# A partition's five rows of a unit side by side in two tables of sums, and a wait for each unit's loads

## The chip, the cores and the metric

The kernel runs on one core of one Trainium2 chip. The metric is the device time of one execution in microseconds (us); lower is better. Three runs of the kernel before took 2320.47, 2320.89 and 2321.14 us: the median is 2320.89 us.

## What is computed

One graph-transformer layer over N = 6250 nodes of C = 256 features: a layer norm, a weighted neighbour sum over 100,000 edges plus a polynomial linear attention, and then a mixture of experts with its own layer norms. Only the last part meets the change:

```python
x = x + gnn(xn, edge_weight, src, dst) + mix(xn, ...)
z = layernorm(x)
# L0_ffn: 16 experts, each token to its best 2
gate_logits = z @ gate_w + gate_b
topk_vals, topk_idx = top_k(gate_logits, 2)
topk_w = softmax(topk_vals)
moe = sum_k topk_w[k] * expert[topk_idx[k]](z)
y = z + moe
x = x + (y - mean(y)) / sqrt(var(y) + 1e-5) * gamma + beta
```

## The kernel before, in words

The 6250 nodes are padded to NK = 49 tiles of 128 tokens. A *unit* is U = 5 tiles (640 tokens); there are NU = 10 units, the last with 4 tiles (`unit_tiles(u)`). The five engines run their own programs (blocks `sync`, `gpsimd`, `scalar`, `vector`, `tensor`) and meet at semaphores. The DMA queue that matters here is SP's.

The program goes through five stages: the edges are sorted by destination; keys are collected while edges are summed; queries are answered while the other edges are summed; the *gate stage* (per unit: layer norm, logits, the two best experts, places); the *expert stage* (113 tiles of 128 slots, each for one expert); and the *last stage*, which puts everything together.

Two tables in device memory, `sum_dram[0]` and `sum_dram[1]`, collect the mixture's sums, a row of 256 f32 (1 KB) for a token. How they are used:

- At the start SP fills `sum_dram[1]` with zeros (line 594, ten stores of 640 KB, for which table and source are plain runs of 5 KB).
- In the gate stage SP stores the normalized tokens z of each unit into `sum_dram[0]` (lines 645-646) from the buffer `zt5[u % 3]`, whose rows in a partition are 1040 bytes apart. ScalarE may write into that buffer again three units later (line 1027). SP issues two loads of expert weights for every unit ahead of that (line 642).
- A token carries its row number with it: `tokU` (line 713, made once by GpSimd) holds the number of row j of partition p inside a unit, and VectorE adds the unit's start (line 1599, `idcol`) and puts it into column C of the token's row (line 1605). GpSimd scatters those rows into the experts' lists (line 804).
- In the expert stage GpSimd adds the weighted result of tile t to `sum_dram[t % 2]` with an indirect DMA whose row numbers are that column (line 824, indices `idxy`). Before tile t's it waits for that of tile t - 2 (line 823).
- In the last stage SP waits until all those DMAs have landed (lines 677-684). Then it loads for each unit its part of both tables, into `zc[u]` and `z1[u]` (line 688): 20 loads, 18 of 640 KB. A row of 1 KB goes to its own place in a partition, and the five rows of a partition lie 128 rows apart in the table. After the first two loads it loads `gamma_b`, one row of 1 KB copied to all 128 partitions (line 691). After all 20 it stores the finished units (line 695).

For unit u of the last stage, VectorE adds the two parts and takes mean and variance of each row (`combine_front`, lines 1626, 1160, 1164); ScalarE takes the root (line 1097); VectorE makes scale and offset (`scales`, lines 1563, 1564); ScalarE normalizes the rows (`combine_rows`, line 1104); GpSimd multiplies by gamma (line 834); VectorE adds x (`combine_out`, line 1634); SP stores. VectorE's order is written out (lines 1747-1753): front(0), scales(0), front(1), scales(1), then front(u), out(u - 2), scales(u).

The loads of units 2i and 2i + 1 count on one semaphore, `s_zl[i]`, 16 for each load; `combine_front` waits until it is 64 (line 1625).

Of the kernel before, what the change touches and what calls it, by code (L numbers as in the profile page):

```python
# [20 lines left out]
P = 128  # L21
N = 6250
E = 100000
C = 256
# [46 lines left out]
U = 5  # L71
NU = NT // U
# [8 lines left out]
def unit_tiles(u):  # L81

    return min(U, NK - u * U)
# [61 lines left out]
def program(nc, x, srcT, dstT, wT, wqkvT, bqkv, wprojT, bproj, temp, gate_w, gate_b, w1, b1T, w2, b2,  # L145
            gamma, beta, out):
    with ExitStack() as ctx:
        def sb(name, shape, dt=F32):
            return ctx.enter_context(nc.sbuf_tensor(name, shape, dt))

        def sem(name):
            return ctx.enter_context(nc.semaphore(name))

        def sems(name, n):
            return [sem(f"{name}{i}") for i in range(n)]
# [14 lines left out]
        sum_dram = [nc.dram_tensor(f"sum_dram{k}", [NP + P, C], F32).ap() for k in range(2)]  # L170
# [16 lines left out]
        tokU = sb("tokU", [P, U])  # L187
# [190 lines left out]
        zt5 = [mid[:, o:o + U * ZW].rearrange("p (u c) -> p u c", u=U) for o in (2528, 3828, 0)]  # L378
# [145 lines left out]
        s_zst = sems("s_zst", 3)  # L524
# [27 lines left out]
        f_meta = sem("f_meta")  # L552
        s_ysc = sems("s_ysc", 4)
        s_xb = sem("s_xb")
        s_zl = sems("s_zl", NU // 2)
        s_cst = sem("s_cst")
        s_crt = sem("s_crt")
        s_csc = sem("s_csc")
# [12 lines left out]
            ADDS.append(ADDS[-1] + sums(what, i))  # L571

        block = ctx.enter_context(nc.Block())

        @block.sync
        def _(sp):
# [51 lines left out]
            def load_w(m, e):  # L628
                if m == 1:
                    sp.dma_start(w1s[:, e], w1[e].rearrange("(c p) f -> p c f", p=P)).then_inc(s_w, 16)  # L630
                else:
                    sp.dma_start(w2s[:, e], w2[e].rearrange("(c p) f -> p c f", p=P)).then_inc(s_w, 16)
# [7 lines left out]
            for u in range(NU):  # L640
                for m, e in pieces[per * u:per * (u + 1)]:
                    load_w(m, e)
                n = unit_tiles(u)
                sp.wait_ge(s_z, u * U + n)
                sp.dma_start(sum_dram[0][u * U * P:(u * U + n) * P, :].rearrange("(u p) c -> p u c", p=P),
                             zt5[u % 3][:, 0:n, 0:C]).then_inc(s_zst[u % 3], 16)
            sp.wait_ge(s_dz, 4)
            sp.wait_ge(s_tab, 1)
            with sp.Fori(0, X // 2) as e:
# [35 lines left out]
            for u in range(NU):  # L685
                n = unit_tiles(u)
                for k, a in ((0, zc[u]), (1, z1[u])):
                    sp.dma_start(a[:, 0:n, :], sum_dram[k][u * U * P:(u * U + n) * P, :].rearrange("(u p) c -> p u c", p=P)
                                 ).then_inc(s_zl[u // 2], 16)
                if u == 0:  # L690
                    sp.dma_start(gamma_b, gamma.partition_broadcast(P)).then_inc(s_gb, 16)
            for u in range(NU):
                sp.wait_ge(s_fo, u + 1)
                n = unit_tiles(u)
# [4 lines left out]
        def _(pool):  # L699
            n = [0]  # L700

            def done(ins):
                n[0] += 1
                ins.then_inc(s_const, 1)
# [5 lines left out]
                                        channel_multiplier=cm))  # L710

            done(pool.memset(eps[:], EPS_LN))
            done(pool.iota(tokU[:], [[P, U]], base=0, channel_multiplier=1, allow_small_or_imprecise_dtypes=True))
            pool.memset(zero, 0.0).then_inc(s_zero, 1)
            done(pool.memset(ident[:], 0.0))
            done(pool.memset(upper[:], 1.0))
# [35 lines left out]
            for m, end in enumerate(BEND):  # L752
                k = m % 2
# [77 lines left out]
            for u in range(NU):  # L831
                pool.wait_ge(s_fn, u + 1)
                n = unit_tiles(u)
# [278 lines left out]
        def _(v):  # L1112


            n = [0]
            base = [0]
# [15 lines left out]
            def link(ins):  # L1132

                mark(ins)
                join()
# [21 lines left out]
            def row_stats(row, u, n=U):  # L1157

                for j in range(n):
                    mark(v.bn_stats(st[:, j, :], row(j)))  # L1160
                join()
                v.sem_inc(s_here, 1)
                for j in range(n):
                    mark(v.bn_aggr(flat(mv[:, ds(u * U + j, 1), :]), st[:, j, :]))
                join()
# [456 lines left out]
            def combine_front(u):  # L1622

                n = unit_tiles(u)
                v.wait_ge(s_zl[u // 2], 64)
                link(v.tensor_tensor(zc[u][:, 0:n, :], zc[u][:, 0:n, :], z1[u][:, 0:n, :], ALU.add))
                row_stats(lambda j: zc[u][:, j, :], u, n)
                v.sem_inc(s_cst, 1)
# [118 lines left out]
            for u in range(NU + 2):  # L1747
                if u < NU:
                    combine_front(u)
                if u >= 2:  # L1750
                    combine_out(u - 2)
                if u < NU:
                    scales(u, s_crt, s_csc)
# [411 lines left out]
```

## Time and profile before

| what | us |
|---|---|
| median of 3 runs without profile | 2320.89 |
| lowest and highest of them | 2320.47, 2321.14 |
| profiled execution: span from first to last instruction | 2504.8 |
| of it: gate stage, start of the first z store to the last z store (line 645) | 1732.8 to 1880.1 |
| of it: expert stage, first to last accumulating DMA issued (line 824) | 1944.8 to 2409.5 |
| of it: last stage, from SP's first load (line 688) to the end | 2413.5 to 2504.8 |

The profile gives no other time for the profiled execution than its span, and that is 183.9 us longer than the median of the runs without profile (the ratio is 1.079). All times of day below are of the profiled execution, counted from its first instruction. Views used: the page's head; the waits (who waited for whom, in total, how often, longest); the timeline (instructions in order of time); one line's instructions with the time from issue to landing of its DMAs; a table of stretches with the busy time of each engine, DMA share and rate; and the chain that ended last.

### The profile page before, as it was taken

What the parts mean: (1) busy time and instruction counts of PE and PEld (TensorE: products, weight loads), DVE (VectorE), ACT (ScalarE), POOL (GpSimd) and SP (SyncE); (2) the same over time, 40 slices, a digit from 0 to 9 for tenths busy, and PEclk for the clock granted to TensorE, in tenths of its full rate; (3) what the DMA queues carried; (4) which work ended last, traced back from release to release, by engine and by line L of the source; (5) the groups of instructions that cost most, each with busy time, mean ns of one, the idle gap of its engine ahead of it and who ended that gap; (6) DMA issues with size and microseconds to landing.
All of it is one profiled execution on the core that took longest, in us unless ns stands there. A gap on an engine that the chain in (4) does not pass through costs nothing.

```text
span 2504.8 us, 43129 instructions
## 1 busy us (share of the span) xinstructions
PE 1933.7 (77%) x11937; PEld 1281.9 (51%) x11938; DVE 1523.4 (61%) x3822; ACT 1094.8 (44%) x3069; POOL 1365.7 (55%) x1265
## 2 busy tenths in 40 slices
PE   5656765788889888788888888887553999999940
PEld 3434542455555554444444434445453888888830
DVE  6988888888888888444444444555343333333348
ACT  4635552333333333445554455444441444444433
POOL 1263444776677766666666666663553455433333
PEclk8768888899999999899999999997555999999975
DMA  8300001222232222233333333346453455555574
GB/s 298 127 29 23 28 28 27 87 88 86 87 90 87 89 88 86 85 97 95 93 95 93 95 99 95 92 93 123 158 184 104 91 95 95 95 95 95 94 201 154
DMA packets 160920, 248.21 MB, mean 99 GB/s; under 512 B 26161, under 2 KB 122803, under 8 KB 160756
## 3 DMA queue, kind: packets, MB, share of 16 engines
q0 software_dynamic: 64496, 144.32, 23.4%
q1 hardware_dynamic: 93300, 99.37, 13.0%
q10 hardware_dynamic: 2960, 2.57, 0.3%
q8 instruction: 74, 1.21, 0.2%
q14 instruction: 90, 0.74, 0.1%
HBM read 182.25 MB, written 63.91 MB: 98 GB/s over the span
## 4 chain that ended last, share of the span: by engine, by line
PE 35%; issue 7%; another core or an unknown queue 7%; ACT 5%; DVE 5%; DMA 1%; ACTq 1%; DVEq 0%; SPq 0%; POOL 0%; POOLq 0%
PE bqk L2121 9%; PE bank L2101 8%; PE b L1852 4%; PE bank L1977 3%; PE bqk L1988 2%; PE b L1866 2%; ACT big L934 2%; ACT big L993 1%; PE bank L2061 1%; PE b L2091 1%; ACT mid L993 1%; PE b L1854 1%; DVE big L1634 1%; DVE st L1160 1%
## 5 line engine op out<-in xcount | busy, mean ns | idle before, releaser
L795 POOL DMA_INDIRECT big<-xn_dram,big x832 | 854.4, 1027 | 426.3 <-issue 220.6
L1852 PE MATMUL b<-big 128*128 128x256 f32 x1468 | 420.7, 414 | 25.2 <-issue 14.9
L1852 PEld LDWEIGHTS b<-big 128*128 128x128 f32 x1468 | 276.1, 203 | 202.6 <-issue 107.4
L1400 DVE TENSOR_TENSOR acc<-acc,b 128x256 f32 x465 | 193.3, 416 | 302.2 <-PE b L1852 152.8
L824 POOL DMA_INDIRECT sum_dram<-mid,idxy x113 | 175.4, 1552 | 279.1 <-ACT mid L1067 218.8
L934 ACT ACTIVATE big<-big 128x128 f32<-128x128 f32 x832 | 265.3, 401 | 41.4 <-DVE big L1376 17.8
L2121 PE MATMUL bqk<-big,mid 128*128 x896 | 223.8, 393 | 25.8 <-issue 24.4
L2101 PEld LDWEIGHTS bank<-late,mid 128*128 128x128 f32 x1808 | 223.3, 195 | 5.9
L2101 PE MATMUL bank<-late,mid 128*128 128x128 f32 x1808 | 223.5, 278 | 0.0
L993 ACT ACTIVATE big<-bank 128x512 f32<-128x512 f32 (+1 forms) x208 | 104.8, 576 | 235.8 <-remote 82.7
L2121 PEld LDWEIGHTS bqk<-big,mid 128*128 128x128 f32 x896 | 162.1, 191 | 65.5 <-issue 46.6
L1726 DVE TENSOR_TENSOR mid<-bqk,mid 128x256 f32<-128x256 f32 x112 | 47.6, 425 | 242.5 <-PE bqk L2121 186.9
L1062 ACT ACTIVATE late<-b 128x256 f32<-128x256 f32 x114 | 43.8, 384 | 267.7 <-PE b L2091 267.7
L1387 DVE SCALAR_TENSOR_TENSOR big<-big 128x512 f32<-128x512 f32 x208 | 141.7, 681 | 28.9 <-ACT big L934 28.1
L1977 PE MATMUL bank<-big 32*128 32x512 f32 (+1 forms) x832 | 124.4, 670 | 31.5 <-ACT big L993 28.1
L1904 PE MATMUL bqk<-big,mid 128*128 128x512 f32 (+1 forms) x392 | 144.1, 511 | 4.9 <-ACT mid L938 4.9
L804 POOL DMA_INDIRECT z_dram<-mid,idxz x98 | 97.9, 999 | 90.4 <-DVE idxz L1620 63.0
L1073 ACT ACTIVATE mid<-bank,b1c 128x128 f32<-128x128 f32 x452 | 129.2, 368 | 20.1 <-issue 12.0
L947 ACT ACTIVATE big<-bqk 128x256 f32<-128x256 f32 x49 | 18.8, 384 | 267.1 <-DVE big L1435 262.4
L1706 DVE COPY mid<-big 128x1024 f32 x115 | 87.6, 761 | 67.3 <-issue 56.2
L993 ACT ACTIVATE mid<-bank 128x512 f32<-128x512 f32 (+1 forms) x208 | 102.7, 578 | 56.8 <-PE bank L1977 50.4
L1418 DVE TENSOR_TENSOR big<-big 128x512 f32<-128x512 f32 x200 | 126.8, 685 | 0.2 <-issue 0.2
(336 smaller groups left out, 3493.3 us busy)
## 6 DMA issues: line engine op xcount, KB each, us to landing
big<-w SPq DMA_DIRECT2D x32, 512.0 KB
mid<-z_dram SPq DMA_DIRECT2D x114, 130.0 KB, 2.1
mid<-b SPq DMA_DIRECT2D x113, 128.0 KB
big<-xn_dram,big POOLq DMA_INDIRECT x832
sum_dram<-mid SPq DMA_DIRECT2D x19, 640.0 KB, 13.6
big<-sum_dram SPq DMA_DIRECT2D x18, 640.0 KB, 8.9
acc<-x_pad SPq DMA_DIRECT2D x10, 640.0 KB, 6.8
xn_dram<-big SPq DMA_DIRECT2D x9, 640.0 KB, 3.2
```

Source lines behind the costliest of these rows:

```text
L795: pool.indirect_dma_start(out=gx[t % GB], out_offset=None, in_=xn_dram, in_offset=bass.IndirectOffsetOnAxis(ap=dstA[:, t:t + 1], axis=0)). ...
L824: pool.indirect_dma_start(out=sum_dram[t % 2], in_=yo[t % 4], in_offset=None, out_offset=bass.IndirectOffsetOnAxis(ap=idxy[t % 4][:, 0:1], ...
L934: act.activation(wd[t % (2 * EB)], iotaP, ACT.Square, scale=-1.0, bias=locA[:, t:t + 1]).then_inc(s_off, 1)
L993: act.activation(feat[g % 2][h][:, 0:n], bank[h][:, 0:n], ACT.Square).then_inc(s_feat, 1)
L1073: a = act.activation(hT[k % 2][:, c, :], ps_hT[k % 2][:, c * P:(c + 1) * P], ACT.Relu, bias=b1c[:, ds(ex * FC + c, 1)])
L1387: v.scalar_tensor_tensor(out=mine, in0=mine, scalar=0.0, in1=wA[:, 4 * q:4 * q + 4].unsqueeze(2).broadcast_to([P, 4, P]), op0=ALU.is_equal ...
L1400: v.tensor_tensor(mine, mine, ps_pair[p % 2][:, C * j:C * (j + 1)], ALU.add).then_inc(s_add, 1)
L1852: a = pe.matmul(ps_pair[p % 2][:, 0:C], wd[t % (2 * EB)], gx[t % GB], start=(j == 0), stop=(j == 1))
L1904: a = pe.matmul(bqk[:, lo:hi], xT[s % 2][:, c, :], wqkv[:, c, lo:hi], start=(c == 0), stop=(c == 1))
L1977: pe.matmul(bank[h][:, 0:n], sel[D * h:D * (h + 1), g, :], qT[z % 2][D * h:D * (h + 1), 0:n], start=True, stop=True).then_inc(s_sel, 1)
L2101: a = pe.matmul(ps_hT[k % 2][:, f * P:(f + 1) * P], w1c[k % 2][:, c, f * P:(f + 1) * P], zT[k % 2][:, c, :], start=(c == 0), stop=(c == 1))
L2121: a = pe.matmul(ps_y2[k % 2], hT[k % 2][:, c, :], w2s[:, ds(ex, 1), c, :].rearrange("p o f -> p (o f)"), start=(c == 0), stop=(c == FC - 1))
```

## The change

A helper gives a unit's part of a table a new order: row p * 5 + j of the unit belongs to row j of partition p, so that a partition's five rows are one run of 5 KB in the table. Zeros, stores, loads and the row numbers agree on it. For the last unit the first four rows of each five are used. Each unit's two loads get a semaphore of their own.

```diff
-        s_zl = sems("s_zl", NU // 2)
+        s_zl = sems("s_zl", NU)
...
+        def unit_rows(table, u, n):
+
+            return table[u * U * P:(u + 1) * U * P, :].rearrange("(p r) c -> p r c", r=U)[:, 0:n, :]
...
-                sp.dma_start(sum_dram[0][u * U * P:(u * U + n) * P, :].rearrange("(u p) c -> p u c", p=P),
-                             zt5[u % 3][:, 0:n, 0:C]).then_inc(s_zst[u % 3], 16)
+                sp.dma_start(unit_rows(sum_dram[0], u, n), zt5[u % 3][:, 0:n, 0:C]).then_inc(s_zst[u % 3], 16)
...
-                    sp.dma_start(a[:, 0:n, :], sum_dram[k][u * U * P:(u * U + n) * P, :].rearrange("(u p) c -> p u c", p=P)
-                                 ).then_inc(s_zl[u // 2], 16)
+                    sp.dma_start(a[:, 0:n, :], unit_rows(sum_dram[k], u, n)).then_inc(s_zl[u], 16)
...
-            done(pool.iota(tokU[:], [[P, U]], base=0, channel_multiplier=1, allow_small_or_imprecise_dtypes=True))
+            done(pool.iota(tokU[:], [[1, U]], base=0, channel_multiplier=U, allow_small_or_imprecise_dtypes=True))
...
-                v.wait_ge(s_zl[u // 2], 64)
+                v.wait_ge(s_zl[u], 32)
```

No engine's instructions change their order. What changes is the shape of SP's DMAs and what VectorE waits for. VectorE at the start of the last stage, before (the last addition of the expert stage, then front(0), scales(0) and the first instruction of front(1)):

```order
L1745 TENSOR_TENSOR mid<-bqk,mid 128x256 [waits s_b2in0,f_y]
L1626 TENSOR_TENSOR big<-big 128x1280 [waits s_zl0,s_xb]
L1160 BN_STATS st<-big 128x6 [waits s_dve]
L1160 BN_STATS st<-big 128x6 x4
L1164 BN_AGGR mv<-st 128x2 [waits s_dve]
L1164 BN_AGGR mv<-st 128x2 x4
L1563 RECIPROCAL rstd<-std 128x5 [waits s_dve,s_crt]
L1564 SCALAR_TENSOR_TENSOR nbias<-mv,rstd 128x5 [waits s_dve]
L1626 TENSOR_TENSOR big<-big 128x1280 [waits s_zl0]
```

and in the change:

```order
L1747 TENSOR_TENSOR mid<-bqk,mid 128x256 [waits s_b2in0,f_y]
L1628 TENSOR_TENSOR big<-big 128x1280 [waits s_zl0,s_xb]
L1162 BN_STATS st<-big 128x6 [waits s_dve]
L1162 BN_STATS st<-big 128x6 x4
L1166 BN_AGGR mv<-st 128x2 [waits s_dve]
L1166 BN_AGGR mv<-st 128x2 x4
L1565 RECIPROCAL rstd<-std 128x5 [waits s_dve,s_crt]
L1566 SCALAR_TENSOR_TENSOR nbias<-mv,rstd 128x5 [waits s_dve]
L1628 TENSOR_TENSOR big<-big 128x1280 [waits s_zl1]
```

The second unit's addition, which waited for the first unit's semaphore, now waits for one of its own; the first addition's semaphore counts two loads where it counted four.

SP's queue in the last stage, before:

```order
L688 DMA big<-sum_dram 128x5x256 [waits s_ysc2,s_ysc3,s_ysc1,f_w,s_ysc0,s_zst0,s_b2in1,s_zst1,s_ztin1,s_zst2,s_b2in0,s_ztin0]
L688 DMA big<-sum_dram 128x5x256
L691 DMA big<-gamma 128x256
L688 DMA big<-sum_dram 128x5x256 x16
L688 DMA big<-sum_dram 128x4x256 x2
L695 DMA y_out<-big 128x5x256 [waits s_fo] x9
```

and in the change:

```order
L691 DMA big<-sum_dram 128x1280 [waits s_ysc2,s_ysc3,s_ysc1,f_w,s_ysc0,s_zst0,s_b2in1,s_zst1,s_ztin1,s_zst2,s_b2in0,s_ztin0]
L691 DMA big<-sum_dram 128x1280
L693 DMA big<-gamma 128x256
L691 DMA big<-sum_dram 128x1280 x16
L691 DMA big<-sum_dram 128x1024 x2
L697 DMA y_out<-big 128x5x256 [waits s_fo] x9
```

The order and the waits stay; each of the 18 full loads is now 128 runs of 1280 elements (5 KB) instead of 640 of 256.

SP's queue at the start of the gate stage, before (weights for the experts, then the first z store):

```order
L632 DMA big<-w 128x4x256 [waits s_qT] x12
L630 DMA big<-w 128x2x512 [waits s_add]
L630 DMA big<-w 128x2x512
L645 DMA sum_dram<-mid 128x5x256 [waits s_z]
L630 DMA big<-w 128x2x512 x2
```

and in the change:

```order
L636 DMA big<-w 128x4x256 [waits s_qT] x12
L634 DMA big<-w 128x2x512 [waits s_add]
L634 DMA big<-w 128x2x512
L649 DMA sum_dram<-mid 640x1x256 [waits s_z]
L634 DMA big<-w 128x2x512 x2
```

The table's side of a z store has become one plain stretch, written as 640 rows; the source's rows lie 1040 bytes apart as before, so a run stays 256 elements long.

## Rows read from the trace of the kernel before

**Rows 1.** The page's head.

```profile
span 2504.8 us, 43129 instructions
```

**Rows 2.** The waits, 2413.5:2505: engine, line, what for, total us, times, longest.

```profile
POOL big L834 <- ACT big L1104: 58.3, 10, 21.5
...
DVE big L1626 <- DMA big<-sum_dram: 16.4, 1, 16.4
```

**Rows 3.** The chain that ended last, 2405:2445: start us, us, what.

```profile
2409.51 3.78 DMA sum_dram<-mid,idxy
...
2413.53 0.39 SPq L688
...
2415.85 9.18 DMA big<-sum_dram
```

**Rows 4.** Timeline, 2400:2505: start us, us, engine, line, operation, [idle before, releaser].

```profile
2409.25 1.28 ACT L1097 ACT_TABLE_LOAD   x1
...
2425.12 1.49 DVE L1626 TENSOR_TENSOR big<-big 128x1280 f32<-128x1280 f32 x1 [16.43 <-DMA big<-sum_dram]
...
2429.62 0.17 DVE L1564 SCALAR_TENSOR_TENSOR nbias<-mv,rstd 128x5 f32<-128x5 f32 x1
2429.71 1.49 DVE L1626 TENSOR_TENSOR big<-big 128x1280 f32<-128x1280 f32 x1
...
2432.54 2.88 POOL L834 TENSOR_TENSOR big<-big 128x1280 f32<-128x1280 f32 x1 [21.49 <-ACT big L1104]
...
2434.20 1.23 DVE L1564 SCALAR_TENSOR_TENSOR nbias<-mv,rstd 128x5 f32<-128x5 f32 x1
2435.36 1.48 DVE L1626 TENSOR_TENSOR big<-big 128x1280 f32<-128x1280 f32 x1
...
2442.55 1.49 DVE L1626 TENSOR_TENSOR big<-big 128x1280 f32<-128x1280 f32 x1
2442.67 2.57 ACT L1104 ACTIVATE big<-big,nbias,rstd 128x256 f32<-128x256 f32 x5 [3.08 <-DVE nbias L1564]
...
2445.32 2.88 POOL L834 TENSOR_TENSOR big<-big 128x1280 f32<-128x1280 f32 x1 [4.32 <-ACT big L1104]
2445.49 53.73 SPq L695 DMA_DIRECT2D y_out<-big  x10
...
2446.54 3.00 DVE L1634 TENSOR_TENSOR big<-big,acc 128x1280 f32<-128x1280 f32 x1
...
2449.75 1.49 DVE L1626 TENSOR_TENSOR big<-big 128x1280 f32<-128x1280 f32 x1
```

**Rows 5.** Line 688 alone, second load, and sixth: issue us, time to landing.

```profile
L688 SPq DMA_DIRECT2D big<-sum_dram x1: 521/521/521, 2414.0 to 2414.0; - x1
...
DMA to landing us min/median/max: 5.6/5.6/5.6
...
L688 SPq DMA_DIRECT2D big<-sum_dram x1: 2943/2943/2943, 2418.0 to 2418.0; - x1
...
DMA to landing us min/median/max: 10.4/10.4/10.4
```

**Rows 6.** Line 691, gamma's load.

```profile
L691 SPq DMA_DIRECT2D big<-gamma x1: 523/523/523, 2414.5 to 2414.5; - x1
...
DMA to landing us min/median/max: 6.8/6.8/6.8
```

**Rows 7.** Stretches: length, five engines busy, granted clock, DMA share, GB/s (last two).

```profile
15.00:20.00 5.00, 2.00 (x11) 1.06 (x12) 4.83 (x23) 1.46 (x2) 0.00 (x0) 1.00 1.05 420
20.00:25.00 5.00, 5.00 (x32) 3.66 (x31) 3.95 (x12) 0.48 (x3) 0.00 (x0) 1.00 1.02 422
...
2416.00:2419.00 3.00, 0.00 (x0) 0.00 (x0) 0.00 (x0) 0.00 (x0) 0.00 (x0) 0.50 1.09 385
2419.00:2421.00 2.00, 0.00 (x0) 0.00 (x0) 0.00 (x0) 0.00 (x0) 0.00 (x0) 0.50 0.96 151
```

**Rows 8.** Line 645, the z stores, in the gate stage.

```profile
L645 SPq DMA_DIRECT2D sum_dram<-mid x10: 366/367/367, 1732.8 to 1880.1; - x10
```

**Rows 9.** The chain that ended last, 1725:1925: start us, us, what.

```profile
1759.65 8.72 another core or an unknown queue
...
1768.78 5.95 another core or an unknown queue
...
1844.72 8.07 another core or an unknown queue
...
1853.20 7.30 another core or an unknown queue
```

**Rows 10.** Line 824, the accumulating DMAs: all of them, then two issues two tiles apart.

```profile
L824 POOL DMA_INDIRECT sum_dram<-mid,idxy x113: 1540/1547/1809, 1944.8 to 2409.5; - x113
...
DMA to landing us min/median/max: 3.6/3.8/4.0
...
2203.80 1.54 POOL L824 DMA_INDIRECT sum_dram<-mid,idxy  x1 [2.88 <-ACT mid L1067]
...
2212.19 1.54 POOL L824 DMA_INDIRECT sum_dram<-mid,idxy  x1 [2.84 <-ACT mid L1067]
```

## The prediction, made before the changed kernel ran

> **What bounds the kernel now.** I read the page's head first: the span is 2504.8 us [rows 1], the median of the runs without profile 2320.89, so the sum below is made in us of the profiled execution and then taken off the median. The change touches three places: the gate stage's stores, the expert stage's row numbers, and the last stage. So I went to the last stage with the view of the waits. One wait there is VectorE's own, and it stands once: 16.4 us for the loads of the tables [rows 2]. GpSimd's much larger total is a sum of ten waits that follow from it and from the loop behind it.
>
> The chain says what that wait is made of [rows 3]: the last accumulating DMA is issued at 2409.51 and takes 3.78 us, SP issues its first load at 2413.53, and the load that releases VectorE is issued at 2415.85 and lands 9.18 us later, at 2425.03. That is the fourth load, the second of unit 1: unit 0's addition waits for unit 1 as well, because the two share a count. The reader is to see in the timeline [rows 4] that from 2413.5 to 2425.1 no compute engine works, and that behind it VectorE's additions come at 2425.12, 2429.71, 2435.36, 2442.55 and 2449.75: from the fourth on 7.20 us apart.
>
> That step of 7.2 us is no wait for loads. It closes through three engines [rows 4]: ScalarE's five rows of a unit (2442.67, 2.57 us), GpSimd's multiplication (2445.32, 2.88 us, to 2448.20), VectorE's addition of x (2446.54 to 2449.54, of which the part before 2448.20 is spent beside GpSimd's), then scale and offset, and ScalarE again. A unit's loads are 2 x 640 KB = 1.31 MB; at 385 GB/s [rows 7] that is 3.40 us. So loads run at twice the pace of the loop, and only the first ones are waited for. What the stage costs is its start plus a loop that the change leaves alone: whatever brings the start forward brings the end forward by as much.
>
> **The change part by part.**
>
> *Own semaphore for a unit.* Unit 0's second load is issued at 2414.0 and lands 5.6 us later [rows 5], at 2419.6. The fourth lands at 2425.03 [rows 3]. Front(0) can start 2425.03 - 2419.6 = 5.4 us earlier. What is late next is unit 1. Front(0) and scales(0) take from 2425.12 to 2429.71, 4.6 us [rows 4], so front(1) would now be ready at 2419.7 + 4.6 = 2424.3 and has to wait for its own loads until 2425.03, 0.8 us. That is covered: scales(1)'s second instruction took 1.23 us against 0.17 us for the same one of unit 0, and it ended at 2435.43, when GpSimd's first multiplication did (2432.54 + 2.88 = 2435.42) [rows 4]. Its 1.06 us of standing still are slack for front(1), as GpSimd's multiplication moves with unit 0. So 5.4 us arrive in full. The other loads are early enough: the sixth, which completes unit 2, lands at 2418.0 + 10.4 = 2428.4 [rows 5], and front(2) would start at 2435.36 - 5.4 = 2430.0. Gamma lands at 2414.5 + 6.8 = 2421.3 [rows 6]; GpSimd wants it at 2432.54 - 5.4 = 2427.1. ScalarE's table load ended at 2410.5 [rows 4], ahead of its first root in any case.
>
> *Runs of 5 KB instead of 1 KB in the loads.* The trace has no read of such runs. The nearest rows are the stretches 15 to 25 us, in which the zeros of `sum_dram[1]`, ten stores in runs of 5 KB, move with others at 420 and 422 GB/s at a DMA share of 1.05 and 1.02; the loads in runs of 1 KB move at 385 GB/s at 1.09 [rows 7]. If reads gain as much, 1.31 MB take 3.11 us instead of 3.40, 0.3 us less; if nothing, 0. I take 0.2. The far end below is the slowest saturated stretch, 151 GB/s at 0.96, in which gamma's load reads one row for all partitions [rows 7]: that is a rival.
>
> The Trainium skill ("DMA: Bandwidth & Descriptors", Specifications) states 512 bytes as the least transfer for line rate, under which 1 KB runs have nothing to gain and this term is 0: the sum would be 5.4 in place of 5.6. The rows' 385 against 420 speak against it, though with writes on one side and reads on the other.
>
> *SP's issue.* The first load was issued in 0.39 us [rows 3] and the second 0.4 us later, while the data takes 3.4 us to move. Whether 128 runs are issued quicker than 640 no row shows; taken at 0, and even 0.4 us less would only bring forward the start of the data.
>
> *The stores of z.* Source runs stay 1 KB, so there is as much to move. SP issues one in 0.37 us [rows 8]; its buffer is written again three units later, and ten stores between 1732.8 and 1880.1 make a unit some 16 us. Taken at 0; bounds under the rivals.
>
> *Row numbers and scattered additions.* `tokU` is one instruction before anything waits for it. The accumulating DMAs go to rows in another order, one of 1 KB each as before. They land in 3.6 to 4.0 us and go out 8.39 us for two tiles [rows 10]; the wait is for the tile before the last, so up to 8.4 us of landing would be hidden. Only the last one's 3.78 us [rows 3] stand on the path; from the narrow spread I take 0, with 0.2 us either way. *Stores of the result* start at 2445.49, when SP has issued all loads [rows 4], with units already finished behind; only the last, at the end, is on the path and it is the same. *Five more semaphores*: 0.
>
> **Sum:** 5.4 + 0.2 = 5.6 us off the span (2504.8 to 2499.2). The waits in it are of bytes and landings, which I see no reason to scale with the profile's 7.9% excess; scaled they would be 5.2. Taken off the median: 2320.9 - 5.6 = **2315.3 us**, 0.24% faster. About 0.2%, 4.64 us, is what a measurement of this kernel tells from no change, so the forecast is not far above that line.
>
> **The rivals.**
>
> *Gamma's load was the gap (no change that can be told).* Between unit 0's landing and unit 1's lie 5.4 us, of which unit 1's own bytes explain 3.40; the other 2.0 are the 151 GB/s stretch [rows 7], gamma's 128 KB. If without profile that load costs only its bytes (0.34 us at 385 GB/s), the gap, and so the gain, is 3.7 + 0.2 = 3.9 us: 2317.0, under the line. For it: single-row reads could suffer more from recording than long ones. Against: the share of 0.96 shows the DMA engines busy then, not waiting. 0.14.
>
> *Long runs read slowly (slower).* Place: the loads of line 688. If 128 streams of 5 KB meet in memory as gamma's do, a unit's loads take t = 1.31 MB / rate. Data flows from 2419.6 - 3.4 = 2416.2. Unit 0's front then starts t - 8.8 us later than before, and unit 1's, with gamma's 2.0 us ahead and 1.06 us of slack gone, sets the later part at 2t - 12.4. Break-even is t = 6.2, 211 GB/s; under 182 GB/s (t = 7.2) each later unit adds its excess over the loop. At 151 GB/s, t = 8.7: 5.0 + 8 x 1.5 = 17 us slower, 2338. Against: 420 GB/s of the 5 KB stores [rows 7]. 0.02.
>
> *The gate stage's code waits move (either side).* The chain there holds waits that no engine of this program ends: 8.72 and 5.95 us in one unit, 8.07 and 7.30 in another [rows 9], while weights, z stores and scattered rows are under way together; other units have none. One such unit more costs about 15 us: 2320.9 - 5.6 + 15 = 2330; one less gives 2300. A store that writes 640 plain rows could shift which bytes are ahead of such a wait. Against: issue, bytes and order of that queue are the same. 0.06 for more, 0.04 for less.
>
> *The change doesn't do what it says.* The gain arrives, but GpSimd's multiplication, or some wait without a row here, still holds unit 0 to the old time: 2321, no change. The rows show nothing that late but the loads. 0.02. *Scattered additions slower than 8.4 us* would set the expert stage's pace: at 8.6 us a tile goes from 4.195 to 4.30, 113 x 0.105 = 12 us, 2327. From 4.0 that is far. 0.01.
>
> **How the numbers follow.** The forecast itself, 2314.3 to 2316.2, has 0.71. Faster by over 0.2%: 0.71 + 0.04 = 0.75. Within 0.2%: 0.14 + 0.02, and 0.01 of the slow reads near break-even = 0.17. Slower: 0.06 + 0.01 + 0.01 = 0.08. The range runs from 2313.2 (0.3 us for the runs, 0.2 for the last addition, and what the start of the loop might still give) to 2318.0 (gamma's case with a us on top); outside stay the gate stage's cases, the slow ones, and a few per cent of the middle ones: under 0.2.
>
> **What would show it.** Right: VectorE's wait for the tables falls from 16.4 to about 10.8 us; front(0) starts about 6.2 us after SP's first load instead of 11.6; additions from the fourth on stay 7.2 us apart; the rate in the first loads is above 385; scales(1)'s second instruction stands still for less than 1.06 us. Wrong: a second wait of VectorE for the tables that is longer than about 1 us; a rate under 300 GB/s behind gamma; or a gate stage (first to last z store, 147.3 us) that has grown or shrunk by more than the last stage has.

## The result, and the profile after

| kernel | median, us | runs | lowest, highest |
|---|---|---|---|
| before, beside the changed kernel | 2320.47 | 7 | 2318.12, 2321.95 |
| changed | 2312.51 | 7 | 2306.31, 2313.63 |

The ratio is 0.9966, with a 95% interval of 0.9955 to 0.9976: 8.0 us faster by medians, and 5.6 to 10.4 us by the interval. That is faster by over 0.2%, as forecast; but the median of 2312.5 lies 0.7 us below the predicted range (2313.2 to 2318.0), and 2.8 us below the predicted 2315.3.

The profiled execution of the changed kernel took 2312.32 us with a span of 2310.5. The span of 2504.8 us of the profile shown before [rows 1] held waits on an unknown queue, 7% of its chain, that a second profile of the same kernel does not have (span 2316.1, of a run of 2317.82 us). The stages ahead of the last are therefore compared with the second one; the last stage is as long in both.

The waits of the changed kernel's last stage (engine, line, what for, total us, times, longest); two of them answer to [rows 2]:

```profile
POOL big L836 <- ACT big L1106: 52.4, 10, 15.6
ACT big L1106 <- DVE nbias L1566: 26.6, 10, 3.7
ACT std L1099 <- DVEq L1630: 24.0, 10, 12.7
DVE big L1628 <- DMA big<-sum_dram: 11.2, 2, 10.6
```

VectorE's wait for the tables has fallen from 16.4 to 10.6 us, and a second, short one has come: 11.2 - 10.6 = 0.6 us. The timeline shows where (it answers to [rows 4]; lines have moved by 2 or 3):

```profile
2225.03 0.81 SPq L691 DMA_DIRECT2D big<-sum_dram  x2
2225.89 0.43 SPq L693 DMA_DIRECT2D big<-gamma  x1
...
2230.86 1.49 DVE L1628 TENSOR_TENSOR big<-big 128x1280 f32<-128x1280 f32 x1 [10.58 <-DMA big<-sum_dram]
...
2236.15 1.49 DVE L1628 TENSOR_TENSOR big<-big 128x1280 f32<-128x1280 f32 x1 [0.62 <-DMA big<-sum_dram]
...
2238.28 2.88 POOL L836 TENSOR_TENSOR big<-big 128x1280 f32<-128x1280 f32 x1 [15.64 <-ACT big L1106]
...
2240.66 0.52 DVE L1566 SCALAR_TENSOR_TENSOR nbias<-mv,rstd 128x5 f32<-128x5 f32 x1
2241.10 1.48 DVE L1628 TENSOR_TENSOR big<-big 128x1280 f32<-128x1280 f32 x1
...
2248.30 1.49 DVE L1628 TENSOR_TENSOR big<-big 128x1280 f32<-128x1280 f32 x1
...
2255.50 1.48 DVE L1628 TENSOR_TENSOR big<-big 128x1280 f32<-128x1280 f32 x1
```

Front(0) starts 2230.86 - 2225.03 = 5.8 us after SP's first load; before it was 11.6 [rows 3, 4]. Front(1) waits 0.62 us for unit 1's own loads, and it costs nothing: scales(1)'s second instruction, which takes 0.17 us where nothing holds it, still takes 0.52 (1.23 before) and ends at 2241.18, just after GpSimd's first multiplication (2238.28 + 2.88 = 2241.16). Front(2) starts 10.24 us after front(0) in this kernel as in the one before [rows 4]. From the fourth addition on a step is 7.20 us, as before. The stage, from SP's first load to the end, takes 2310.5 - 2225.0 = 85.5 us against 91.3 in the first and 91.4 in the second profile of the kernel before.

The stretches of the changed kernel that answer to [rows 7] (the last two columns are DMA share and GB/s):

```profile
2228.00:2229.00 1.00, 0.00 (x0) 0.00 (x0) 0.00 (x0) 0.00 (x0) 0.00 (x0) 0.50 1.05 405
...
2230.00:2231.00 1.00, 0.00 (x0) 0.00 (x0) 0.14 (x1) 0.00 (x0) 0.00 (x0) 0.50 0.32 88
2231.00:2232.00 1.00, 0.00 (x0) 0.00 (x0) 1.00 (x1) 0.00 (x0) 0.00 (x0) 0.50 0.29 112
...
2236.00:2237.00 1.00, 0.00 (x0) 0.00 (x0) 0.85 (x1) 1.00 (x3) 0.00 (x0) 0.50 1.04 430
...
2250.00:2254.00 4.00, 0.00 (x0) 0.00 (x0) 3.71 (x11) 1.28 (x3) 2.88 (x1) 0.50 1.02 422
```

Loads in runs of 5 KB move at 405 to 430 GB/s, where runs of 1 KB moved at 385. Between unit 0's and unit 1's bytes lies gamma's load, with 88 and 112 GB/s.

So the profile shows 5.8 us, and the medians 8.0. What the other 2 us are was the question for the experiments. **Theory A**: the change pays 5.8 us at the start of the last stage and nothing elsewhere. **Theory B**: the new rows win another 2 us in the gate or the expert stage. **Theory C**, which goes with A: the 2 us are scatter of the runs, that is, the times of one and the same code differ by that much.

### The profile page after: what moved, and what is told of

The parts are those of the page before. It is cut to its first block, busy times and chain, and to the rows that moved or that the text cites. A ratio compares the mean times of both kernels' runs of the same rounds, so it can differ in the third digit from the quotient of the medians.

```text
span 2310.5 us, 43082 instructions
## 1 busy us (share of the span) xinstructions
PE 1877.7 (81%) x11890; PEld 1265.8 (55%) x11938; DVE 1524.0 (66%) x3822; ACT 1092.0 (47%) x3069; POOL 1361.9 (59%) x1265
## 4 chain that ended last, share of the span: by engine, by line
PE 40%; POOL 6%; issue 4%; DVE 4%; DMA 2%; ACT 2%; DVEq 0%; SPq 0%; POOLq 0%; ACTq 0%
PE bqk L2123 9%; PE bank L2103 9%; PE b L1854 6%; PE bank L1979 3%; POOL z_dram L806 3%; PE bqk L1990 3%; POOL big L797 2%; PE b L1868 2%; PE b L2093 1%; DMA big<-xn_dram,big 1%; PE b L1856 1%; DVE big L1636 1%; PE bqk L2025 1%; PE bqk L1998 1%; PE bqk L1997 1%
## 5 line engine op out<-in xcount | busy, mean ns | idle before, releaser
L1854 PE MATMUL b<-big 128*128 128x256 f32 x1468 | 401.5, 400 | 8.5 <-DVE acc L1402 3.2
L1854 PEld LDWEIGHTS b<-big 128*128 128x128 f32 x1468 | 265.9, 195 | 172.5 <-DVE acc L1402 76.8
L2123 PEld LDWEIGHTS bqk<-big,mid 128*128 128x128 f32 x896 | 161.0, 189 | 65.6 <-issue 47.8
L1906 PEld LDWEIGHTS bqk<-big,mid 128*128 128x128 f32 x392 | 71.9, 193 | 97.9 <-issue 56.6
```

The lines of the kernel that those rows point to most:

```text
L1854: a = pe.matmul(ps_pair[p % 2][:, 0:C], wd[t % (2 * EB)], gx[t % GB], start=(j == 0), stop=(j == 1))
L1906: a = pe.matmul(bqk[:, lo:hi], xT[s % 2][:, c, :], wqkv[:, c, lo:hi], start=(c == 0), stop=(c == 1))
L2123: a = pe.matmul(ps_y2[k % 2], hT[k % 2][:, c, :], w2s[:, ds(ex, 1), c, :].rearrange("p o f -> p (o f)"), start=(c == 0), stop=(c == FC - 1))
```

## The experiments

**The kernel before again**, for a second profile and a measure of scatter.

> The kernel before, unchanged, for a profile that stands beside that of the changed kernel. Theory A (the change pays only at the start of the last stage): time within 0.1% of the kernel before; gate stage and expert stage as long as in the changed kernel's profile within 0.5 us each (first to last z store 109.4 us, first to last accumulating DMA as there); the last stage, from SP's first load to the end, 91.3 us as in the first profile, 5.8 us longer than the changed kernel's 85.5. Theory B (2 us of the 8 come from elsewhere, by the new rows): gate stage or expert stage is 2 us longer than in the changed kernel. Theory C (the 2 us are scatter of the runs): no stage but the last differs, and the runs of one kernel spread over 2 us or more.

Measured: 2318.92 us (11 runs, 2316.25 to 2321.67) beside 2319.19 for the kernel before (31 runs, 2317.20 to 2322.85); ratio 0.9999, interval 0.999 to 1.0008. The same code spreads over 5 us. Its timeline in the last stage:

```profile
2224.73 0.96 SPq L688 DMA_DIRECT2D big<-sum_dram  x2
...
2236.38 1.49 DVE L1626 TENSOR_TENSOR big<-big 128x1280 f32<-128x1280 f32 x1 [16.50 <-DMA big<-sum_dram]
```

Front(0) comes 11.65 us after SP's first load. The stages ahead of the last are as long as in the changed kernel: the ten z stores and the accumulating DMAs of this kernel, then of the changed one:

```profile
L645 SPq DMA_DIRECT2D sum_dram<-mid x10: 366/367/367, 1590.9 to 1700.2; - x10
...
L824 POOL DMA_INDIRECT sum_dram<-mid,idxy x113: 1539/1546/1803, 1755.5 to 2220.7; - x113
```

```profile
L649 SPq DMA_DIRECT2D sum_dram<-mid x10: 366/518/582, 1593.5 to 1702.9; - x10
...
L826 POOL DMA_INDIRECT sum_dram<-mid,idxy x113: 1539/1547/1797, 1755.1 to 2221.1; - x113
```

The gate stage's stores take 109.3 and 109.4 us, the expert stage 465.2 and 466.0: nothing gained in either. The stretch between them is 55.3 and 52.2, so from the first z store to SP's first load of the last stage this kernel takes 633.8 us and the changed one 631.6. This pair alone would allow Theory B's 2 us. But over the eight profiles of this and the following experiments, the changed kernel's included, that length is 631.2 to 633.8 us with the old rows (three profiles) and 631.6 to 633.3 with the new ones (five): the difference lies within the scatter of the old rows, and no gain of the new ones is seen.

**Only the own semaphores**, tables as before.

```diff
-        s_zl = sems("s_zl", NU // 2)
+        s_zl = sems("s_zl", NU)
...
-                                 ).then_inc(s_zl[u // 2], 16)
+                                 ).then_inc(s_zl[u], 16)
...
-                v.wait_ge(s_zl[u // 2], 64)
+                v.wait_ge(s_zl[u], 32)
```

> Only the own semaphore for each unit, tables as before. Theory A: 5.4 us faster than before (2315.1), front(0) some 6.1 us after SP's first load, and 385 GB/s in the loads. Theory B: also 5.4, as its other 2 us hang on the rows. Rival (runs of 5 KB carry the gain): under 2 us.

Measured: 2313.84 us (11 runs), 5.4 faster by medians; ratio 0.9974, interval 0.9965 to 0.9983. Its timeline:

```profile
2226.82 0.96 SPq L688 DMA_DIRECT2D big<-sum_dram  x2
...
2232.86 1.49 DVE L1626 TENSOR_TENSOR big<-big 128x1280 f32<-128x1280 f32 x1 [10.86 <-DMA big<-sum_dram]
...
2238.18 1.49 DVE L1626 TENSOR_TENSOR big<-big 128x1280 f32<-128x1280 f32 x1 [0.65 <-DMA big<-sum_dram]
...
2242.68 0.50 DVE L1564 SCALAR_TENSOR_TENSOR nbias<-mv,rstd 128x5 f32<-128x5 f32 x1
```

Front(0) starts 6.04 us after SP's first load, 5.6 us earlier than before (5.4 were expected), and the stage takes 2312.5 - 2226.8 = 85.7 us, where the whole change gives 85.5. The loads still move at 385 GB/s (2240 to 2252 us, a DMA share of 1.09), as expected. The semaphores alone give the gain that the profiles show.

**Only the new order of rows**, with the shared semaphore.

```diff
-        s_zl = sems("s_zl", NU)
+        s_zl = sems("s_zl", NU // 2)
...
-                    sp.dma_start(a[:, 0:n, :], unit_rows(sum_dram[k], u, n)).then_inc(s_zl[u], 16)
+                    sp.dma_start(a[:, 0:n, :], unit_rows(sum_dram[k], u, n)).then_inc(s_zl[u // 2], 16)
...
-                v.wait_ge(s_zl[u], 32)
+                v.wait_ge(s_zl[u // 2], 64)
```

(the difference is to the changed kernel)

> Only the new order of rows, a shared semaphore for two units as before. Theory A: unit 1's loads land 11.1 us after SP's first load instead of 11.5, so 0.4 us faster than before (2320.1). Theory B: 2.4 us faster (2318.1), and the 2 us stand in the gate or the expert stage. Rival (long runs carry the gain): 5 us or more.

Measured: 2319.11 us (11 runs); ratio 0.9999, interval 0.999 to 1.0008, so 2.4 us (0.9990) is just at the interval's end and 5 us far outside. Its timeline and a stretch of it:

```profile
2225.92 0.81 SPq L691 DMA_DIRECT2D big<-sum_dram  x2
...
2237.11 1.49 DVE L1628 TENSOR_TENSOR big<-big 128x1280 f32<-128x1280 f32 x1 [15.82 <-DMA big<-sum_dram]
```

```profile
2240.00:2252.00 12.00, 0.00 (x0) 0.00 (x0) 10.41 (x34) 6.03 (x13) 4.78 (x2) 0.50 1.02 422
```

Front(0) comes 11.19 us after SP's first load, 0.46 earlier than before, and the loads move at 422 GB/s, where those of the last experiment moved at 385 over the same 12 us of the profile: the faster loads are there, and worth half a microsecond at unit 1 (0.4 were expected).

**Gamma's load behind unit 1's.**

```diff
-                if u == 0:
+                if u == 1:
                     sp.dma_start(gamma_b, gamma.partition_broadcast(P)).then_inc(s_gb, 16)
```

> The changed kernel with gamma's load behind unit 1's loads instead of unit 0's. If GpSimd's first multiplication sets the end of scales(1), as the 0.52 us of its second instruction say: unit 1 lands some 2 us earlier, VectorE's second wait of 0.6 us goes, and the time is that of the changed kernel within 0.2 us. If unit 1's landing sets it: 0.6 us faster or more. If gamma then comes too late for GpSimd (it wants it 13 us after SP's first load): slower.

Measured: 2313.30 us (9 runs), 5.9 faster than before; ratio 0.9975, interval 0.9965 to 0.9984.

```profile
2227.19 1.91 SPq L691 DMA_DIRECT2D big<-sum_dram  x4
...
2233.10 1.49 DVE L1628 TENSOR_TENSOR big<-big 128x1280 f32<-128x1280 f32 x1 [10.72 <-DMA big<-sum_dram]
...
2237.69 1.49 DVE L1628 TENSOR_TENSOR big<-big 128x1280 f32<-128x1280 f32 x1
...
2240.53 2.87 POOL L836 TENSOR_TENSOR big<-big 128x1280 f32<-128x1280 f32 x1 [15.79 <-ACT big L1106]
...
2242.19 1.23 DVE L1566 SCALAR_TENSOR_TENSOR nbias<-mv,rstd 128x5 f32<-128x5 f32 x1
```

```profile
2232.00:2234.00 2.00, 0.00 (x0) 0.00 (x0) 0.90 (x1) 0.00 (x0) 0.00 (x0) 0.50 0.98 399
```

VectorE's second wait is gone, scales(1)'s second instruction takes 1.23 us again and ends (2243.42) with GpSimd's multiplication (2243.40), and the stage takes 2312.8 - 2227.2 = 85.6 us, as in the changed kernel. The 0.6 us of waiting for unit 1 were covered.

**The changed kernel again.**

> The changed kernel, unchanged, timed again beside the kernel before. Theory A with scatter (the gain is the last stage's 5.9 us and the 8.0 of the first timing held 2 us of scatter): 5.5 to 6.3 us faster than before, as with the semaphores alone (5.4 by medians) and with gamma's load moved (5.9). Theory B (the changed kernel gains 2 us more, which neither part gives alone): 7.5 us or more.

Measured: 2313.21 us (6 runs) beside 2319.91 (13 runs): 6.7 us faster by medians; ratio 0.9967, interval 0.9955 to 0.9979. That is between what A and B expected, and the interval (4.9 to 10.4 us) holds both. Its stage takes 2312.3 - 2227.0 = 85.3 us. The time alone does not decide. In the stages, the four profiles so far with own semaphores have a last stage of 85.3 to 85.7 us and the three with the shared one 90.9 to 91.4, and ahead of the last stage no gain is seen.

**A semaphore for four units**, tables as before: the suspected wait made longer.

```diff
-        s_zl = sems("s_zl", NU // 2)
+        s_zl = sems("s_zl", -(-NU // 4))
...
-                                 ).then_inc(s_zl[u // 2], 16)
+                                 ).then_inc(s_zl[u // 4], 16)
...
-                v.wait_ge(s_zl[u // 2], 64)
+                v.wait_ge(s_zl[u // 4], 32 * min(4, NU - 4 * (u // 4)))
```

> Tables as before, a semaphore shared by four units: unit 0's addition waits for eight loads. If the start of the last stage moves the end by as much: in the first profile the eighth load lands 18.3 us after SP's first, 6.7 us later than the fourth, so front(0) starts some 18.3 us after SP's first load and the time is 6.7 us longer than before, the step of 7.2 us unchanged. If the loop has slack to make up for it: under 3 us longer.

Measured: 2326.17 us (7 runs), 6.3 slower by medians; ratio 1.0032, interval 1.0021 to 1.0044.

```profile
2222.42 0.95 SPq L688 DMA_DIRECT2D big<-sum_dram  x2
...
2240.54 1.49 DVE L1626 TENSOR_TENSOR big<-big 128x1280 f32<-128x1280 f32 x1 [22.80 <-DMA big<-sum_dram]
```

Front(0) comes 18.12 us after SP's first load, and the stage takes 2320.2 - 2222.4 = 97.8 us, 6.4 longer than before. What the start loses, the end loses: 6.5 us later at front(0), and 6.7 were expected.

**VectorE's order turned** to front(u), scales(u), out(u - 2), in the changed kernel.

```diff
                 if u < NU:
                     combine_front(u)
+                    scales(u, s_crt, s_csc)
                 if u >= 2:
                     combine_out(u - 2)
-                if u < NU:
-                    scales(u, s_crt, s_csc)
```

> The changed kernel with VectorE's order in the last stage turned to front(u), scales(u), out(u - 2). If the step of 7.2 us is the chain through the rows, the multiplication, the addition of x and only then the next scale: the addition of x runs beside ScalarE's rows, a step falls to some 6.3 us (1.49 + 1.73 + 0.6 + 0.55 + 0.4 + 1.48), and the time is 6 us under the changed kernel, 12 under the kernel before. Rival: VectorE's two-operand instructions and GpSimd's multiplication keep each other waiting in the new order too, the step stays at 7 us or more: within 2 us of the changed kernel.

Measured: 2304.72 us (5 runs), 15.2 under the kernel before and 8.5 under the changed one beside it; ratio to before 0.9931, interval 0.9917 to 0.9945. One step of its loop:

```profile
2256.29 0.17 DVE L1566 SCALAR_TENSOR_TENSOR nbias<-mv,rstd 128x5 f32<-128x5 f32 x1
2256.37 1.48 DVE L1636 TENSOR_TENSOR big<-big,acc 128x1280 f32<-128x1280 f32 x1
2256.49 2.57 ACT L1106 ACTIVATE big<-big,nbias,rstd 128x256 f32<-128x256 f32 x5 [0.46 <-DVE nbias L1566]
2257.77 1.48 DVE L1628 TENSOR_TENSOR big<-big 128x1280 f32<-128x1280 f32 x1
2259.13 2.89 POOL L836 TENSOR_TENSOR big<-big 128x1280 f32<-128x1280 f32 x1 [3.09 <-ACT big L1106]
2259.29 1.73 DVE L1162 BATCH_NORM_STATS2 st<-big 128x6 f32<-128x256 f32 x5
...
2262.26 0.17 DVE L1566 SCALAR_TENSOR_TENSOR nbias<-mv,rstd 128x5 f32<-128x5 f32 x1
2262.34 1.49 DVE L1636 TENSOR_TENSOR big<-big,acc 128x1280 f32<-128x1280 f32 x1
```

A step is 2262.34 - 2256.37 = 5.97 us instead of 7.20, the addition of x takes 1.48 us instead of 3.00, as GpSimd's multiplication now falls beside the statistics, and the stage takes 2304.1 - 2228.7 = 75.4 us. That is more than expected: a step of 6.3 us and 6 us under the changed kernel were, and the stage is 10.1 us shorter, the median 8.5. It beats both kernels, and shows from the other side that the chain through three engines, not the loads, set the step that the prediction left unchanged.

## Why the prediction was right in its mechanism and wrong in its range

- *The wait and its end*: right. Predicted: a wait that falls from 16.4 to about 10.8 us, and a front(0) 6.2 us after SP's first load. The trace has 10.6 and 5.8. The semaphores alone give 6.04.
- *Unit 1 is next, and covered*: right. Predicted a wait of 0.8 us of 1.06 that are free; the trace has 0.62, with 0.35 of standing still left (0.52 - 0.17), and the kernel with gamma's load moved shows that removing that wait does not shorten the stage (85.6 us against 85.5).
- *Runs of 5 KB*: right in size. Predicted 0.2 us, from 420 GB/s against 385; measured 6.04 - 5.83 = 0.2 us at unit 0 (0.1 to 0.4 over the four profiles with both parts) and 0.46 at unit 1, with 422 GB/s in the loads. By themselves they cannot be told from no change. The Trainium skill ("DMA: Bandwidth & Descriptors", Specifications), by which runs of 512 bytes already reach line rate, differs from the rows here. The same page of the Trainium skill (Why small descriptors are slow) names a fixed overhead of about 3 cycles for each packet beside beats of 32 bytes: an estimate from these figures is 35/32 against 163/160 cycles, 7% between runs of 1 and 5 KB; the rows show 385 to 422, 10%.
- *The loop carries the start through*: right. The step stays at 7.20 us, and the kernel with four units on a semaphore moves the end by 6.4 us where its front(0) moves by 18.12 - 11.65 = 6.5.
- *Gate and expert stage at nothing*: no gain or loss is shown. Their lengths agree to 1 us between the second profile of before and the changed kernel's. By the sign that the prediction set, a gate stage that has shrunk from 147.3 us by more than the last stage, it would have been wrong (the changed kernel has 109.4). But the kernel before has 109.3 in its second profile: the 147.3, and the waits of 5.95 to 8.72 us from which the rival of the gate stage took its 15 us [rows 9], belonged to one profile and not to the kernel.
- *The rivals*: that gamma's load costs only its bytes without a profile would have left a gain of 3.9 us, and the measured interval (5.6 to 10.4) does not hold that. The argument against it was weak: the stretch of that load runs at a share of 0.3 in the changed kernel and of 0.93 with the rows alone, so the share of 0.96 that the prediction read is no lasting property of that load. Long runs do not read slowly (422 GB/s).
- *The failed step is the low end of the range, 2313.2.* The sum was 5.6 us, and the stages give 5.8 to 5.9. The range below it was built from 0.3 us for the runs of 5 KB, 0.2 for the last addition and what the loop's start might still give, so it reached to 7.7 us of gain. Measured, these come to 0.1 to 0.4 us in the loads, 0.1 in the time from the last addition's issue to SP's first load (4.02 us before, 3.93 changed) and 0 in the loop's start (10.24 us in both). What is left of the 8.0 us stands in no stage of the profiles, and the range had no term for it: as far as the runs show, it is the scatter of the measurement. The prediction took the 0.2% that a measurement can tell, 4.64 us, as a bound of the chances only, while its range reaches 2.1 us below the forecast and 2.7 above. Runs of one and the same code spread over 5 us (2316.25 to 2321.67), and the interval of the gain, 5.6 to 10.4 us, reaches from the sum itself to almost twice that. The first median, of 7 runs, was 8.0 us below; the second, of 6, was 6.7; the two variants with the same last stage gave 5.4 and 5.9, which taken off 2320.9 lie inside the range. Another 0.4 us is the starting point: the kernel before has a median of 2320.47 over seven runs, where the prediction started from 2320.89 over three.

Whether a microsecond or so of the 6.7 and 8.0 is a gain of the two parts together stays open: the times' intervals allow it, no stage of the profiles shows it, and it was not tried with more runs. Against it stands the kernel with gamma's load moved, which has both parts too and gains 5.9 us (3.7 to 8.1).

## What to carry to other kernels

Where a stage starts with loads, look at what the first instruction's semaphore counts: a count shared by two pieces makes the first wait for the second's bytes. Here a steady loop of other engines followed, and the whole difference arrived at the end, while longer runs in the loads were worth only the first piece's few tenths. Ask then what is late next and whether something else covers it. When the forecast is a few us of a few thousand, the range needs the spread of the runs as a term of its own, and a steady step of several engines is worth writing out: reordering two lines of it gave more here than the change itself.

## What the runs showed of the hardware that was not expected

- Copying one 1 KB row to 128 partitions, 128 KB, holds up the loads behind it: 88 and 112 GB/s for 2 us in the changed kernel, 151 before [rows 7]. With that load moved back, the 2 us that are slow in the changed kernel (5 to 7 us after SP's first load) run at 399 GB/s, the slow stretch follows later (145 GB/s from 2235 to 2237 us), and unit 1's addition finds its data ready.
- A small instruction of VectorE (128 x 5 elements, 0.17 us) stood still until GpSimd's multiplication ended, in each profile where the two met: it took 1.23 us, or between 0.45 and 1.17 where it came later. BATCH_NORM_STATS2 beside the same multiplication kept its 1.73 us.
- SP's issue of a z store went from 0.37 us to a median of 0.52 when the table's side became 640 plain rows; nothing waited for it.
- Part of the scatter goes with TensorE's granted clock, as a mean over the execution (1.00 is 2.4 GHz, 0.50 is 1.2 GHz): of the 31 runs of the kernel before, the 14 at 0.897 or more have a median of 2318.9 us and the 6 at 0.892 or less 2320.8. SP's first z store, behind code that differs only in one index table, comes anywhere from 1590.9 to 1596.3 us in the eight profiles after the first, nearly in the order of the last stage's length and latest where that stage is shortest. Whether that is more than chance no run shows.
